# A transformer tail reordered: queries and keys of both halves first, self scores and heads on quarters of the TensorE array, softmax norm on GpSimd

## The edit

Queries and keys of both halves are projected first, and v after the scores of all four pairs. The queries lose their zeros: one engine writes a whole 128x256 tile (ScalarE all queries and the keys of the second half, VectorE the keys of the first). Scores and heads are made by matmuls of 64x64 on the four quarters of the array, in the order of opposite quarters; heads leave PSUM in pieces of 128x512. The product with the inverse sums moves to GpSimd, each pair has its own `att` tile, the clearing of the query tile is gone, and the last five feed-forward weight tiles are transposed after v. The load of `l_w` is issued after that of `w_gate`. The diff, cut to its core:

```diff
-    att = sb("att", [P, 2, 2 * NT, SQ], at=wp_at + 6 * W4)
+    att = [sb(f"att{i}", [P, 2 * NT, SQ], at=(wp_at + 6 * W4 if i < 2 else base + 2 * W4) + (i % 2) * W4 // 2)
+           for i in range(NI)]
...
-    q2 = sb("q2", [P, NT, NB // 2, P], at=base)
-    kT2 = sb("kT2", [P, NT, HT], at=base + 2 * W4)
+    q2 = sb("q2", [P, NT, HT], at=base)
+    kT2 = sb("kT2", [P, NT, HT], at=base + W4)
...
-        PROJ = [(kind, h, n) for h, kinds in ((0, "qkv"), (1, "vqk")) for kind in kinds
-                for n in range(4 if kind == "v" else NT)]
+
+        PROJ = [(kind, h, n) for h in range(2) for kind in "qk" for n in range(NT)] + [("v", n // 4, n % 4) for n in range(NT)]
+        HALF = 2 * NT
+
+        def by_dve(u):
+            kind, h, _ = PROJ[u]
+            return kind == "v" or (kind == "k" and h == 0)
...
+                    ("q", 1): {3: 12, 4: 13, 6: 14, 7: 15}, ("k", 1): {1: 16, 2: 17, 4: 18, 5: 19}}
 
...
-        def heads2_piece(i, c, half, part):
-            b, t0, lo = 2 * i + c // 2, (c % 2) * 4, half * DH
-            return (heads2[lo:lo + DH, part, t0:t0 + 4, b * SQ:(b + 1) * SQ],
-                    ps[lo:lo + DH, HEAD_BANKS[i][c], :].rearrange("p (t n) -> p t n", n=P)[:, :, lo:lo + DH])
+            return WT_FIRST[n] if n < 4 else 4 + n % 4 if n < WT_N - 1 else 3
+
+        def heads2_piece(i, e, part):
+            b = 2 * i + e
+            return heads2[:, part, :, b * SQ:(b + 1) * SQ]
+
+        def heads2_src(i, e):
+            return ps[:, SELF_BANK[i] + e, :].rearrange("p (t q) -> p t q", q=SQ)
...
-            sp.wait_ge(y_filled, NI)
-            sp.dma_start(nat[3][:], l_w.rearrange("(k p) n -> p k n", p=P)).then_inc(nat_loaded[3], 16)
             for n, w in enumerate((w_gate, w_up, w_down)):
                 sp.wait_ge(wt_filled, 4 * n + 4)
                 sp.dma_start(fint[n][:], w.rearrange("(r p) d -> p r d", p=P)).then_inc(f_loaded[n], 16)
+                if n == 0:
+                    sp.wait_ge(y_filled, NI)
+                    sp.dma_start(nat[3][:], l_w.rearrange("(k p) n -> p k n", p=P)).then_inc(nat_loaded[3], 16)
...
-            pool.wait_ge(hp_last, 1)
-            for half in range(2):
-                lo, hi = half * DH, half * DH + DH
-                if half:
-                    pool.wait_ge(q2_zeroed, 1)
-                pool.memset(q2[lo:hi, :, :, DH - lo:P - lo], 0.0).then_inc(q2_zeroed, 1)
-
-            pool.wait_ge(q2_zeroed, 2)
-            for n in range(3):
+            def scale(n):
                 pool.wait_ge(f_loaded[n], 16)
                 pool.tensor_scalar(fnat[n], fint[n][:], 1.0 / 127.0, None, ALU.mult).then_inc(f_scaled, 1)
+
+            def soft_norm(i):
+                pool.wait_ge(col_inv, i + 1)
+                pool.tensor_tensor(att[i][:], att[i][:], colinv[:, i % 2, :].unsqueeze(2).broadcast_to([P, 2 * NT, SQ]),
+                                   ALU.mult).then_inc(att_ready, 1)
+
+            scale(0)
+            scale(1)
+            soft_norm(0)
+            soft_norm(1)
+            scale(2)
+            soft_norm(2)
+            soft_norm(3)
...
-                act.activation(att[:, i % 2, :, :], att[:, i % 2, :, :], ACT.Exp, scale=SCALE).then_inc(s_exp, 1)
-
-            act.wait_ge(q2_zeroed, 2)
+                act.activation(att[i][:], att[i][:], ACT.Exp, scale=SCALE).then_inc(s_exp, 1)
+
             act.wait_ge(rows_loaded, 16 * 4)
-            for u, (kind, h, t) in enumerate(PROJ):
-                if kind == "v" and h == 1 and t == 0:
-                    soft_exp(0)
-                    soft_exp(1)
-                if kind != "v":
+            for u, (kind, h, t) in enumerate(PROJ[:2 * HALF]):
+                if not by_dve(u):
                     act.wait_ge(p_filled, u + 1)
-                if kind == "q":
-                    act.activation(q2[0:DH, t, :, 0:DH],
-                                   ps[0:DH, proj_bank(u), 0:HT].rearrange("p (b q) -> p b q", q=SQ),
-                                   ACT.Identity, bias=qb_col[0:DH, t:t + 1]).then_inc(p_act, 1)
-                if kind == "k":
-                    act.activation(kT2[:, t, :], ps[:, proj_bank(u), 0:HT], ACT.Identity,
-                                   bias=kb_col[:, t:t + 1]).then_inc(p_act, 1)
+                    dst, bias = (q2, qb_col) if kind == "q" else (kT2, kb_col)
+                    act.activation(dst[:, t, :], ps[:, proj_bank(u), 0:HT], ACT.Identity, bias=bias[:, t:t + 1]
+                                   ).then_inc(p_act, 1)
                 if wt_after(u) is not None:
                     wt_split_hi(wt_after(u))
                 if (kind, h, t) == ("q", 0, 6):
                     xnT_split_hi(1, 1)
+                if (kind, h, t) in (("q", 1, 2), ("q", 1, 5)):
+                    soft_exp(t // 3)
 
...
             def heads2_hi(i):
-                for n, c in enumerate(C_ORDER):
-                    act.wait_ge(c_filled, 4 * i + n + 1)
-                    for half in range(2):
-                        dst, src = heads2_piece(i, c, half, 0)
-                        ins = act.activation(dst, src, ACT.Copy)
-                    ins.then_inc(c_hi, 1)
-
+                for e in range(2):
+                    act.wait_ge(c_filled, 2 * i + e + 1)
+                    act.activation(heads2_piece(i, e, 0), heads2_src(i, e), ACT.Copy).then_inc(c_hi, 1)
+
+            soft_exp(2)
+            soft_exp(3)
             heads2_hi(0)
             heads2_hi(1)
-            soft_exp(2)
-            soft_exp(3)
+            for n in range(20, WT_N):
+                wt_split_hi(n)
             table(ACT.Sqrt, 4)
+            ln_sqrt(2, 0)
             heads2_hi(2)
-            ln_sqrt(2, 0)
+            heads2_hi(3)
             ln_sqrt(2, 1)
-            heads2_hi(3)
             xnT_split_hi(2, 0)
...
+                dve.tensor_tensor(att[i][:], sc, colmax[:, i % 2, :].unsqueeze(2).broadcast_to([P, 2 * NT, SQ]),
+                                  ALU.subtract).then_inc(s_shifted, 1)
+
+            def soft_sum(i):
+                dve.wait_ge(s_exp, i + 1)
+                dve.tensor_reduce(colsum[:, i % 2, :], att[i][:], AX.X, ALU.add).then_inc(col_sum, 1)
+                dve.wait_ge(col_sum, i + 1)
                 if i >= 2:
-                    dve.wait_ge(c_filled, 4 * (i - 1))
-                dve.tensor_tensor(att[:, i % 2, :, :], sc, colmax[:, i % 2, :].unsqueeze(2).broadcast_to([P, 2 * NT, SQ]),
-                                  ALU.subtract).then_inc(s_shifted, 1)
-
-            def soft_norm(i):
-                dve.wait_ge(s_exp, i + 1)
-                dve.tensor_reduce(colsum[:, i % 2, :], att[:, i % 2, :, :], AX.X, ALU.add).then_inc(col_sum, 1)
-                dve.wait_ge(col_sum, i + 1)
+                    dve.wait_ge(att_ready, i - 1)
                 dve.reciprocal(colinv[:, i % 2, :], colsum[:, i % 2, :]).then_inc(col_inv, 1)
-                dve.wait_ge(col_inv, i + 1)
-                dve.tensor_tensor(att[:, i % 2, :, :], att[:, i % 2, :, :],
-                                  colinv[:, i % 2, :].unsqueeze(2).broadcast_to([P, 2 * NT, SQ]), ALU.mult).then_inc(att_ready, 1)
 
             def heads2_lo(i):
-                for n, c in enumerate(C_ORDER):
-                    dve.wait_ge(c_hi, 4 * i + n + 1)
-                    for half in range(2):
-                        dst, src = heads2_piece(i, c, half, 1)
-                        ins = dve.tensor_tensor(dst, src, heads2_piece(i, c, half, 0)[0].bitcast(F32), ALU.subtract)
-                    ins.then_inc(c_ready, 1)
+                for e in range(2):
+                    dve.wait_ge(c_hi, 2 * i + e + 1)
+                    dve.tensor_tensor(heads2_piece(i, e, 1), heads2_src(i, e), heads2_piece(i, e, 0).bitcast(F32),
+                                      ALU.subtract).then_inc(c_ready, 1)
+
+            def v_add(n):
+                u, i, c = 2 * HALF + n, n // 2, n % 2
+                dve.wait_ge(p_filled, u + 1)
+                dve.tensor_tensor(v2[:, i, c * 512:(c + 1) * 512], ps[:, proj_bank(u), :],
+                                  vb_row[:, c * 512:(c + 1) * 512], ALU.add).then_inc(p_dve, 1)
 
             dve.wait_ge(rows_loaded, 16 * 4)
-            dve.wait_ge(q2_zeroed, 2)
-            for u, (kind, h, n) in enumerate(PROJ):
-                if kind == "v":
-                    if h == 1 and n == 0:
-                        soft_shift(0)
-                        soft_shift(1)
-                    i, c = 2 * h + n // 2, n % 2
+            for u, (kind, h, n) in enumerate(PROJ[:2 * HALF]):
+                if by_dve(u):
                     dve.wait_ge(p_filled, u + 1)
-                    dve.tensor_tensor(v2[:, i, c * 512:(c + 1) * 512], ps[:, proj_bank(u), :],
-                                      vb_row[:, c * 512:(c + 1) * 512], ALU.add).then_inc(p_dve, 1)
-                if kind == "q":
-                    dve.wait_ge(p_filled, u + 1)
-                    dve.tensor_scalar(q2[DH:P, n, :, DH:P],
```

(204 more changed lines are left out.)

## The computation

```python
x = x + xattn(layernorm(x), ctx)       # cross attention over 1601 keys per batch
x = x + attn(layernorm(x), ...)
x = x + ffn(layernorm(x), ...)         # silu(gate) * up, hidden 768

def attn(x, q_w, q_b, k_w, k_b, v_w, v_b, l_w, l_b):      # per batch and head, P = 64
    q = einsum('bsd,hpd->bhsp', x, q_w) + q_b             # k and v likewise
    scores = einsum('bhqp,bhkp->bhqk', q, k) / sqrt(P)
    attn = softmax(scores, axis=2)                        # over the queries, not the keys
    ctx = einsum('bhqk,bhkp->bqhp', attn, v)
    return concat(ctx) @ l_w.T + l_b
```

## Baseline

| what | value |
|---|---|
| median of 3 runs | 854.98 us (854.82 to 856.58) |
| the profiled execution's own time | 854.68 us |
| its span in the profile | 852.9 us |
| TensorE busy | 821.1 us, 96% of the span |
| VectorE busy | 609.9 us, 72% |
| ScalarE busy | 381.2 us, 45% |
| GpSimd busy | 531.6 us, 62% |
| one GpSimd TENSOR_TENSOR, 128x512 to fp32r (L414) | 1,222 ns mean |
| chain that ended last | PE 74%, POOL 9%, DVE 7%, ACT 6% |

### Profiler output for the unedited kernel

How to read it: one execution, slowest core, us unless ns; L and a number is a source line. 1 busy time by engine, 2 the same in 40 slices (tenths; PEclk the granted TensorE clock), 3 DMA queues, 4 the chain that set the end, 5 groups by cost and what they waited for, 6 DMA issues and landing times.

```text
span 852.9 us, 17878 instructions
## 1 busy us (share of the span) xinstructions
PE 821.1 (96%) x7322; PEld 798.4 (94%) x7322; DVE 609.9 (72%) x1088; ACT 381.2 (45%) x774; POOL 531.6 (62%) x456
## 2 busy tenths in 40 slices
PE   6999999999999999999999999999999999999788
PEld 6899999999999999999999999999999999888778
DVE  5877776777677767776777677767776765778875
ACT  5554444444444444444444444444444334546542
POOL 4375669656856696569566966696668999340000
PEclk9999999999999999999999999999999999999999
DMA  8200002000200020002000100011100013310000
GB/s 281 78 1 2 1 2 78 2 1 2 78 2 2 1 78 2 2 1 78 1 2 1 46 34 2 1 31 49 55 28 2 1 39 111 122 41 1 2 1 25
DMA packets 14769, 27.37 MB, mean 32 GB/s; under 512 B 2776, under 2 KB 12768, under 8 KB 13664
## 3 DMA queue, kind: packets, MB, share of 16 engines
q1 hardware_dynamic: 14400, 25.97, 9.0%
q10 hardware_dynamic: 288, 0.26, 0.1%
HBM read 25.71 MB, written 0.52 MB: 31 GB/s over the span
## 4 chain that ended last, share of the span: by engine, by line
PE 74%; POOL 9%; DVE 7%; ACT 6%; issue 2%; DMA 0%; SPq 0%; ACTq 0%; POOLq 0%; DVEq 0%
PE ps L1050 29%; PE ps L1099 28%; PE ps L996 6%; POOL pr L414 4%; PE ps L1031 3%; ACT pr L533 2%; PE ps L1084 2%; PE ps L1042 2%; DVE heads L914 2%; ACT pf L534 1%; ACT ctxs L542 1%; POOL headsP L444 1%; PE ps L1072 1%; POOL ctxs L409 1%; DVE m L755 1%
## 5 line engine op out<-in xcount | busy, mean ns | idle before, releaser
L414 POOL TENSOR_TENSOR pr<-pf,pr 128x512 fp32r<-128x512 f32 (+1 forms) x224 | 266.6, 1222 | 141.7 <-ACT pf L534 141.0
L1099 PE MATMUL ps<-pr,ctxs 128*128 128x256 f32 (+1 forms) x2496 | 321.7, 285 | 0.6 <-POOL pr L414 0.6
L1099 PEld LDWEIGHTS ps<-pr,ctxs 128*128 128x128 f32 (+1 forms) x2496 | 305.9, 191 | 2.7 <-POOL pr L414 1.0
L1050 PE MATMUL ps<-qp,ctxA 128*128 128x256 f32 x1536 | 209.1, 287 | 0.0
L755 DVE TENSOR_TENSOR m<-ps,m 128x256 f32<-128x256 f32 (+1 forms) x384 | 162.5, 423 | 58.5 <-PE ps L1050 46.7
L1050 PEld LDWEIGHTS ps<-qp,ctxA 128*128 128x128 f32 x1536 | 190.9, 190 | 2.2
L779 DVE TENSOR_TENSOR pf<-ps,mb 128x512 f32<-128x512 f32 (+1 forms) x224 | 129.6, 644 | 53.8 <-ACT mb L525 52.6
L533 ACT ACTIVATE pr<-pf 128x512 fp32r<-128x512 f32 (+1 forms) x224 | 132.9, 593 | 68.9 <-PE ps L1099 68.2
L525 ACT ACTIVATE mb<-ps 128x256 f32<-128x256 f32 x32 | 12.3, 385 | 272.5 <-PE ps L1065 272.5
L534 ACT ACTIVATE pf<-pf 128x512 f32<-128x512 f32 (+1 forms) x224 | 132.1, 590 | 0.0
L1050 PE MATMUL ps<-qp,ctxB 128*128 128x256 f32 (+1 forms) x960 | 119.4, 281 | 0.7
(11 more groups left out here) (107 smaller groups left out, 839.1 us busy)
## 6 DMA issues: line engine op xcount, KB each, us to landing
raw<-in_ctx_dram SPq DMA_DIRECT2D x8, 1536.0 KB
WKs<-in_L_xattn_WK_dram SPq DMA_DIRECT2D x4, 256.0 KB, 7.3
WQs<-in_L_xattn_WQ_dram SPq DMA_DIRECT2D x4, 256.0 KB, 7.2
WVs<-in_L_xattn_WV_dram SPq DMA_DIRECT2D x1, 1024.0 KB, 10.6
WOs<-in_L_xattn_WO_dram SPq DMA_DIRECT2D x1, 1024.0 KB, 5.6
nat<-in_L_attn_q_w_dram SPq DMA_DIRECT2D x1, 1024.0 KB, 5.8
nat<-in_L_attn_k_w_dram SPq DMA_DIRECT2D x1, 1024.0 KB, 9.8
nat<-in_L_attn_v_w_dram SPq DMA_DIRECT2D x1, 1024.0 KB, 12.1
```

Source lines behind the costliest of these rows:

```text
L414: pool.tensor_tensor(pair(pr[:, 1, :, :], i), pair(pf, i), pair(pr[:, 0, :, :], i).bitcast(F32), ALU.subtract).then_inc(lo_done, 1)
L1050: ins = pe.matmul(ps[0:keys(j), j // 2, (j % 2) * QW:(j % 2 + 1) * QW], ctxT(b, c, j)[:, k, :], qp[:, qp_slot(g), a, k, :], start=(r == 0) ...
L1099: ins = pe.matmul(ps[:, OB, k * QW:(k + 1) * QW], ctxs[0:r, j, c, k * P:(k + 1) * P], pr[0:r, a, j, :], start=(j == 0 and a + c == 0), sto ...
```

## On the chip

Faster: a run takes 1.8% less time than it did.

The changed kernel takes 839.85 us (median of 5, 837.75 to 841.42) where the one before takes 854.98 us: ratio 0.9821, interval 0.9804 to 0.9838, 15.1 us less. The profiled execution took 841.42 us with a span of 839.6 us.

A forecast was written before the change was run, and what follows sets the result against it. The prediction took VectorE to bound the tail and TensorE to become the limit after the change. From 855 us it took 8 us for fuller TensorE and 2 us for overlapping quarters: 845 us, range 838.5 to 851.

The forecast's parts named there:

- VectorE sets the pace: In the tail after about 738 us VectorE limits: from 800 to 820 us busy 19.1 of 20 us, TensorE 13.3.
- 16.7 us less on VectorE, the norm hidden on GpSimd: Heads' low parts 8.0 us less, half queries to key tiles 3.8, norm 4.9 to GpSimd at some 2.4, mostly hidden.
- TensorE becomes the limit, 8 us from fuller TensorE: Between 740 and 823 us TensorE idles some 12 us; with VectorE eased 8 us are gained, some waits stay.
- 2 us from overlapping quarters: In scores and heads, overlap of opposite quarters saves up to half of some 15 us; 2 us counted.
- The other side: a quarter pass at 58 ns, 862 us: Each quarter matmul costs as much as a 128-column one; scores and heads double, 15 us more; chance of slower 0.07.

## Looking back

### Why the prediction was right, and where a term was off

The time fell from 854.98 to 839.85 us, 15.1 us; the forecast was 10 us less, 845 us, with a range of 838.5 to 851.

**Main cause.** At the end of self-attention VectorE set the pace: 8.5 of TensorE's 11.9 idle us lay there, and VectorE's low parts of the heads alone were 41.5% of the chain from 787 to 819 us. The change took 15.2 us of work off VectorE (71.6 to 56.4 us between the first query projection and the feed-forward), beside 13.5 off ScalarE; call that the relief. It let the cheaper scores and heads, made on quarters of TensorE's array, count. Neither of the two is enough by itself. In the kernel's old order, quarters without the relief gave 1.5 us (853.13, beside 854.65 for the kernel before), the relief without the cheaper stages some 6 us (848.97, beside the same 854.65, with stages that came out longer than before's), and both together 13.5 us (841.48, beside 854.98). With the old work of VectorE and ScalarE put back into the changed kernel it took 860.12 us: without the relief nothing of the gain is left.

**"VectorE sets the pace."** Right for the end. From 800 to 820 us it was busy 19.1 of 20 us before; with the quarters but without the relief it was still busy 18.3 of 20 us while TensorE had 11.5. "After about 738 us" was too wide: from 738.8 to 788.5 us TensorE was busy 46.3 of 49.7 us in the kernel before.

**"16.7 us less on VectorE, the norm hidden on GpSimd."** Right: the three items fell by 8.4, 4.1 and 4.9 us, 17.4 together. The net is 15.2 us; the largest item the other way is one VectorE operation of 3.96 us, 0.41 elsewhere, beside a conversion on GpSimd, which begins 4 us earlier than before (739.45 against 743.50 us). A norm takes 1.91 us on GpSimd, not the 2.4 estimated from twice a 128x512 operation. In the changed kernel no heads waited for it; in the old order, with all else changed, the last two pairs' heads did, by 0.93 and 0.79 us. (GpSimd's last work in the kernel before ends at 760.6 us, not about 766.)

**"TensorE becomes the limit, 8 us from fuller TensorE."** Right in size: its idle time in the stretch fell by 7.2 us, from 11.9 to 4.6. What stays is where the prediction put some of it, at the keys of the first half on VectorE behind the bias sums:

```profile
749.79 3.13 DVE L858 TENSOR_TENSOR xs<-xs,lb_row 128x256 f32<-128x256 f32 x1
...
756.54 0.41 DVE L858 TENSOR_TENSOR xs<-xs,lb_row 128x256 f32<-128x256 f32 x1
```

One of these sums took 3.13 us, beside a conversion on GpSimd, where another took 0.41. Before the scores of the first half TensorE was idle for 2.5 us, and the chain runs over VectorE until 756.2 us, 1.2 us before they start. The scores and the 24 passes of the next projections then ran at granted clocks of 0.76 and 0.73.

**"2 us from overlapping quarters."** This is the term that was mis-sized. The four stages of scores and heads fell from 15.4 to 8.9 us, 6.5 us. The prediction priced a 64-column pass at 29 ns from matmuls of another shape, called that cost-neutral, and then counted a guess for overlap. With the quarters taking turns a pass costs 16.4 ns. Another 1.5 us came from the last output projection, 24 passes in 4.6 us before at a granted clock of 0.62 and 3.1 us after, which the sum left out. These two are nearly all of the 8.2 us by which TensorE was busy less; with the 7.2 us of idle time that makes the stretch's 15.4 us. That is a balance of TensorE's time and no split by cause: the cheaper stages pay only with the relief.

**"The other side: a quarter pass at 58 ns, 862 us."** It did not happen with the order that the change uses, but the danger was real: with the same matmuls issued one quarter after the other a pass took 50 ns and the kernel 862.12 us, slower than before. The order of issue alone decides between 2.1 and 6.4 us for a stage. The Trainium skill, page "TensorEngine Tiling (Array Packing)", section "Key Properties", says that different tiles can load weights and multiply in parallel; the trace agrees, 16.4 against 50 ns a pass.

**The new order of q, k, scores and v** was given no price of its own. With all else changed and the old order kept the kernel took 841.48 us, 1.6 us above the full change, with overlapping intervals; whether the order is worth anything isn't settled. It needs the relief more than the old order does: with the old work of VectorE and ScalarE the new order took 860.12 us, the old one 853.13, both with quarters.

### What to carry to other kernels

Find the engine that paces the stretch first: a saving on the one that waits is mostly waited away (quarters alone brought 1.5 us), and counts once the pacing engine is eased (with VectorE and ScalarE relieved in the old order, the cheaper stages took the kernel from 848.97 to 841.48 us). Small matmuls on parts of the array gain by the order in which they are issued; let neighbours in the program lie on different parts, and price them from a row of that very pattern. Evict a matmul's result in few wide pieces: 8 of 128x512 took 5.1 us where 32 of 64x256 took 13.5.

### What the runs showed of the hardware that was not expected

- Fp32 passes of 64x64 by 64 columns: 16.4 ns when the matmuls go from quarter to quarter, 50 ns when eight of them follow on one quarter.
- A VectorE operation between SBUF tensors can take many times its usual time beside GpSimd. In the changed kernel:

```profile
739.45 4.10 POOL L476 TENSOR_SCALAR fint<-fint 128x1536 f32<-128x1536 int32 x1 [11.10 <-DMA fint<-in_L_ffn_w_gate_dram]
...
739.73 3.96 DVE L701 TENSOR_SCALAR xn<-xs,meanvar,rstd 128x256 f32<-128x256 f32 x1
```
  The same operation takes 0.41 us at 801.86 us; here it ends as GpSimd's conversion does. The Trainium skill, page "SBUF — State Buffer", section "SBUF: two separate sides", tells of a port pair that GpSimd and some of VectorE's operations share under an exclusive lock, held for a whole instruction; the trace agrees, with 3.96 against 0.41 us. The kernel before has a case too, a bias sum of 2.83 us beside the conversions. VectorE operations that read PSUM ran beside later conversions at their usual 0.69 us.
- In streams of passes this short TensorE pauses with no wait that the profile shows ("issue"), 0.9 to 1.8 us at a time, in the three runs that had the old order with quarters. What causes it stays open.
